# First attention of a fused block: queries and keys from raw rows in plain f32, value weights applied to the key sum

## The edit

The rows of the first attention are transposed as they came (`turn-0`), copied once (`xa`), and multiplied in plain f32 with query and key weights only (`qk`, 256 columns for each tile). The mean is taken out by the weights: `centre-0` multiplies them by the identity minus 1/128 on TensorE, and `wa` copies them to SBUF. The factor 1/std enters as the scale of Exp and Relu (`exps`, `relus`; three of the eight `relus` are on VectorE). Queries come out by rows and are transposed behind elu+1 (`qT`). Values are not made: `rx` on GpSimd scales the raw rows, `acc` sums keys times those, and the sum is copied (`kx`), transposed and copied (`kxt`) and multiplied with the value weights (`kvm`) before `diag`. The steps `norm`, `q`, `kv`, `q_exp`, `kv_exp`, `q_phi`, `k_phi`, `hi` and `lo` of the first attention and the split of its weights go. The identity is loaded behind the first rows, heads, projection weights and bias behind the other weights. TensorE's warm-up has 7 products where it had 16. The clearing of `vnext` and `ids` move to a later place on GpSimd, and the four lists are in a new order throughout. Removed lines outside the lists are left out below.

```diff
-WARM_UP = 16
+WARM_UP = 7
...
     "pe": """
-turn-0-0 kv-0-0 turn-0-1 kv-0-1 q-0 kv-1-0 kv-1-1 turn-0-2 q-1 acc-0 turn-0-3 kv-2-0 kv-2-1 q-2 kv-3-0 kv-3-1 acc-1
-q-3 acc-2 acc-3 centre-1 ao-0 centre-2 ao-1 at-0 pr-0 at-1 turn-1-0 ao-2 f1-0-0 turn-1-1 f1-0-1 pr-1 f1-0-2 f1-0-3
-at-2 f1-1-0 f1-1-1 f2-0-0 f2-0-1 pr-2 turn-1-2 f1-1-2 f1-1-3 ao-3 turn-1-3 f1-2-0 f1-2-1 f2-1-0 f1-2-2 f1-2-3 f2-1-1
...
+turn-0-0 centre-0 turn-0-1 qk-0 qk-1 turn-0-2 turn-0-3 qk-2 qk-3 qk-4 qk-5 acc-0 qk-6 acc-1 qk-7 qT-0 acc-2 qT-1 acc-3
+qT-2 kxt qT-3 kvm ao-0 ao-1 centre-1 at-0 centre-2 pr-0 at-1 turn-1-0 ao-2 pr-1 f1-0-0 f1-0-1 turn-1-1 f1-0-2 f1-0-3
+at-2 f1-1-0 f1-1-1 f2-0-0 f2-0-1 pr-2 turn-1-2 f1-1-2 f1-1-3 ao-3 f1-2-0 turn-1-3 f1-2-1 f1-2-2 at-3 f1-2-3 f2-1-0
...
     "act": """
-w_hi-0 hi-0-0 kv_exp-0-0 hi-0-1 kv_exp-0-1 q_exp-0 kv_exp-1-0 hi-0-2 kv_exp-1-1 q_exp-1 hi-0-3 kv_exp-2-0 kv_exp-2-1
-q_exp-2 kv_exp-3-0 kv_exp-3-1 q_exp-3 w_hi-1 w_hi-2 aT_copy-0 hi-1-0 aT_copy-1 relu-0-0 hi-1-1 relu-0-1 sq-0-0 sq-0-1
...
+xa-0 wa-0 xa-1 exps-0 relus-0 exps-1 relus-1 exps-2 xa-3 relus-3 exps-3 exps-4 wa-1 exps-5 relus-5 exps-6 relus-7
+exps-7 qT-0 qT-1 kxt qT-2 qT-3 w_hi-1 aT_copy-0 w_hi-2 aT_copy-1 hi-1-0 relu-0-0 relu-0-1 hi-1-1 relu-0-2 relu-0-3
...
     "dve": """
-stats-0-0 stats-0-1 norm-0-0 stats-0-2 lo-0-0 norm-0-1 stats-0-3 lo-0-1 k_phi-0-0 norm-0-2 k_phi-0-1 norm-0-3 lo-0-2
-k_phi-1-0 q_phi-0 k_phi-1-1 lo-0-3 k_phi-2-0 k_phi-2-1 k_phi-3-0 k_phi-3-1 q_phi-1 q_phi-2 diag q_phi-3 heads-0 w_lo-1
-heads-1 w_lo-2 x1-0 stats-1-0 lo-1-0 heads-2 lo-1-1 x1-1 sq-0-2 stats-1-1 stats-1-2 y-0 spike-0-0 spike-0-1 x1-2
...
+stats-0-0 stats-0-1 stats-0-2 stats-0-3 xa-2 phi-0 phi-1 relus-2 phi-2 phi-3 relus-4 phi-4 phi-5 relus-6 phi-6 phi-7
+kx ks diag heads-0 heads-1 w_lo-1 w_lo-2 x1-0 lo-1-0 heads-2 sq-0-1 lo-1-1 sq-0-2 x1-1 stats-1-0 stats-1-1 y-0 sq-1-0
...
     "pool": """
-vnext_zero ids centre rstd-0-0 rstd-0-1 w_lo-0 rstd-0-2 bias-0 rstd-0-3 rstd-1-0 bias-1 bias-2 sq-1-1 rstd-1-1
...
+centre rstd-0-0 rstd-0-1 rstd-0-2 rstd-0-3 rx-0 rx-1 bias-0 rx-2 rx-3 bias-1 bias-2 sq-0-0 rstd-1-0 rstd-1-1 lo-1-3
+ids rstd-1-2 vnext_zero rstd-1-3 bias-3 rstd-2-0 sq-3-1 rstd-1-4 rstd-2-1 sq-4-2 lo-2-2 rstd-2-2 lo-3-0 sq-5-0
...
+        xa = sb("xa", 2, W)
+        wa = sb("wa", 3 * C)
+        kx = sb("kx", C)
+        kxt = sb("kxt", C)
...
+        phi = sb("phi", T, 2, C)
...
+        qphi = vnext[:].rearrange("p t c -> p (t c)")
...
+        def copy_rows(eng, copy, g):
+            eng.wait_ge(x0T_ready, g + 1)
+            if g >= 2:
+                eng.wait_ge(qk_ready, 2 * (g - 1))
+            copy(xa[:, g % 2, :], (MB, H1)[g % 2][:]).then_inc(*one(done["xa", g]))
+        def copy_weights(eng, copy, k):
+            eng.wait_ge(centred[0], 1)
+            a, b = ((0, 2 * C), (2 * C, 3 * C))[k]
+            copy(wa[:, a:b], O[:, a:b]).then_inc(*one(done["wa", k]))
+        def copy_sums(eng, copy):
+            eng.wait_ge(sum_ready, 1)
+            copy(kx[:], H0[:, 0:C]).then_inc(*one(done["kx",]))
+        def copy_sumsT(eng, copy):
+            eng.wait_ge(kxt_ready, 1)
+            copy(kxt[:], H1[:, 0:C]).then_inc(*one(done["kxt",]))
+        def copy_qT(eng, copy, g):
+            eng.wait_ge(qphiT_ready, g + 1)
+            copy(qphi[:, W * g:W * g + W], (O, MB)[g % 2][:]).then_inc(*one(done["qT", g]))
+        def pair_bank(n):
+            return (S0, S1, P0, P1)[n % 4]
+        def relus_wait(eng, n):
+            eng.wait_ge(rstd_ready[0], n // 2 + 1)
+            eng.wait_ge(qk_ready, n + 1)
+            if n >= 2:
+                eng.wait_ge(phi_ready, n - 1)
...
+                if g == 0:
+                    sp.dma_start(id_sb[:], ident).then_inc(id_in, 16)
+            for dst, src, arrived in ((RAW[1], w_fc, wf_in), (RAW[2], w_rope, wr_in),
                                       (wd[:].rearrange("p m c -> p (m c)"), w_down, wd_in),
...
+                                      (heads_sb[:], heads, small_in), (wp[:], w_proj, small_in),
+                                      (bias[:], b_proj.partition_broadcast(P), small_in), (mask_sb[:], mask, mask_in)):
...
+                elif step[0] == "rx":
+                    g = step[1]
+                    pool.wait_ge(rstd_ready[0], g + 1)
+                    pool.wait_ge(x_in[g], 16)
+                    nc.gpsimd.tensor_tensor(
+                        vone[:, TG * g:TG * g + TG, 0:C], xs[:, TG * g:TG * g + TG, :],
+                        rstd[:, 0, TG * g:TG * g + TG].unsqueeze(2).to_broadcast([P, TG, C]),
+                        ALU.mult).then_inc(rx_ready, 1)
...
+                    pool.wait_ge(ao_ready, G)
                     nc.gpsimd.memset(vnext[:], 0.0).then_inc(vnext_zero, 1)
...
             act.dma_start(RAW[0], w_qkv).then_inc(wa_in, 16)
...
+                elif step[0] == "exps":
+                    n = step[1]
+                    act.wait_ge(rstd_ready[0], n // 2 + 1)
+                    act.wait_ge(qk_ready, n + 1)
                     if n >= 2:
...
+                        act.wait_ge(phi_ready, n - 1)
+                    for t in range(2):
+                        o = 2 * C * t
+                        last = nc.scalar.activation(ebuf[:, n % 2, o:o + 2 * C], pair_bank(n)[:, o:o + 2 * C], ACT.Exp,
+                                                    scale=rstd[:, 0, 2 * n + t:2 * n + t + 1])
+                    last.then_inc(ek_ready, 1)
+                elif step[0] == "relus":
+                    n = step[1]
+                    relus_wait(act, n)
+                    for t in range(2):
+                        o = 2 * C * t
+                        last = nc.scalar.activation(rbuf[:, n % 2, o:o + 2 * C], pair_bank(n)[:, o:o + 2 * C], ACT.Relu,
+                                                    scale=rstd[:, 0, 2 * n + t:2 * n + t + 1])
+                    last.then_inc(*one(done["relus", n]))
...
+                elif step[0] == "relus":
+                    n = step[1]
+                    relus_wait(dve, n)
+                    dve.wait_ge(ek_ready, n + 1)
+                    for t in range(2):
+                        o = 2 * C * t
+                        last = nc.vector.tensor_scalar(rbuf[:, n % 2, o:o + 2 * C], pair_bank(n)[:, o:o + 2 * C],
+                                                       rstd[:, 0, 2 * n + t:2 * n + t + 1], 0.0, ALU.mult, ALU.max)
+                    last.then_inc(*one(done["relus", n]))
+                elif step[0] == "phi":
+                    n = step[1]
+                    dve.wait_ge(ek_ready, n + 1)
+                    dve.wait_ge(*done["relus", n])
                     nc.vector.scalar_tensor_tensor(
...
+                        out=flat[:, W * n:W * n + W], in0=ebuf[:, n % 2, :], scalar=1.0, in1=rbuf[:, n % 2, :],
+                        op0=ALU.min, op1=ALU.add).then_inc(phi_ready, 1)
+                elif step[0] == "ks":
+                    dve.wait_ge(small_in, 48)
+                    dve.wait_ge(*done["kx",])
+                    nc.vector.tensor_scalar(bd[:, C:C + HEADS], heads_sb[:, C:C + HEADS], H0[:, C:C + 1], None,
+                                            ALU.mult).then_inc(ks_ready, 1)
                 elif step[0] == "diag":
 
                     dve.wait_ge(small_in, 48)
...
+                    dve.wait_ge(kvm_ready, 1)
+                    nc.vector.tensor_tensor(bd[:, 0:C], H0[:, 3 * C:4 * C], heads_sb[:, 0:C],
                                             ALU.mult).then_inc(diag_ready, 1)
...
                 if step[0] == "centre":
 
                     k = step[1]
...
+                    bank = (O, H1, MB)[k]
+                    if k == 0:
                         pe.wait_ge(centre_ready, 1)
                     pe.wait_ge((wa_in, wf_in, wr_in)[k], 16)
                     claim(bank)
                     nc.tensor.matmul(bank[:, 0:WEIGHTS[k][1]], centre[:], RAW[k], start=True, stop=True).then_inc(
                         centred[k], 1)
...
+                    reader[bank.name] = (w_lo[k], 1) if k else done["wa", 1]
+                elif step[0] == "turn" and step[1] == 0:
+                    g = step[2]
+                    bank = (MB, H1)[g % 2]
+                    pe.wait_ge(x_in[g], 16)
+                    claim(bank)
+                    for t in range(TG):
+                        last = nc.tensor.transpose(bank[:, C * t:C * t + C], xs[:, TG * g + t, :], id_sb[:])
+                    last.then_inc(x0T_ready, 1)
+                    reader[bank.name] = done["xa", g]
...
+                elif step[0] == "qk":
+                    n = step[1]
+                    g = n // 2
+                    bank = pair_bank(n)
+                    pe.wait_ge(*done["xa", g])
+                    pe.wait_ge(*done["wa", 0])
                     claim(bank)
                     for t in range(2):
...
+                        o = C * (2 * (n % 2) + t)
+                        last = nc.tensor.matmul(bank[:, 2 * C * t:2 * C * t + 2 * C], xa[:, g % 2, o:o + C],
```

(147 more changed lines are left out.)

166 lines of the change are left out of this document (31 added, 135 removed).

## What the kernel has to compute

```python
x = L0_attn_a_x                                            # (1, 2048, 128)
x = x + attn_a(layernorm(x), Wqkv, Wproj, bproj)           # the change acts here
x = x + ffn(layernorm(x), W_fc, W_proj)
x = x + attn_b(layernorm(x), Wq, Wk, Wv)                   # causal softmax attention
x = x + ffn(layernorm(x), W_fc, W_proj)

def attn_a(x, Wqkv, Wproj, bproj):                         # 16 heads of 8
    q, k, v = split(einsum('btc,ec->bte', x, Wqkv))
    q, k = elu(q) + 1, elu(k) + 1
    kv = einsum('bnhd,bnhm->bhdm', k, v)
    k_sum = k.sum(axis=1)
    out = einsum('bnhd,bhdm->bnhm', q, kv)
    out = out / (einsum('bnhd,bhd->bnh', q, k_sum) + 1e-6)[..., None]
    return einsum('btc,oc->bto', out, Wproj) + bproj
```

## Where the time went without the edit

| | kernel before |
|---|---|
| time, median of 3 runs (lowest to highest) | 193.72 us (193.69 to 195.14) |
| span of the profiled execution | 191.4 us |
| busy: PE, DVE, ACT, POOL | 176.8, 148.2, 115.2, 48.5 us |
| PE busy in the first 8 us, 8 to 12, 12 to 16 us | 5.38 (all warm-up), 1.60, 3.70 us |
| granted TensorE clock, 8 to 12, 12 to 16, 16 to 20 us | 0.96, 0.61, 1.00 |
| PE busy 16 to 28, 28 to 32, 32 to 36 us | all of it, 3.19, 3.63 us |
| ACT busy 16 to 24 us | all of it |
| first statistics of rows (they wait for the rows' transfer) | 4.15 us |
| first `rstd` ready, last `rstd` ready | 6.9, 14.9 us |
| share of the chain that ended last: PE, DVE, ACT | 52%, 9%, 2% |

### Profiler output for the unedited kernel

How to read it: one execution, slowest core, us unless ns; L and a number is a source line. 1 busy time by engine, 2 the same in 40 slices (tenths; PEclk the granted TensorE clock), 3 DMA queues, 4 the chain that set the end, 5 groups by cost and what they waited for, 6 DMA issues and landing times.

```text
span 191.4 us, 3938 instructions
## 1 busy us (share of the span) xinstructions
PE 176.8 (92%) x1265; PEld 158.5 (83%) x1268; DVE 148.2 (77%) x465; ACT 115.2 (60%) x270; POOL 48.5 (25%) x74
## 2 busy tenths in 40 slices
PE   7569997999999989889999999999999999999971
PEld 2259986998979968878988999999989989999960
DVE  1888569878578987998997787595959399945984
ACT  2239962757858898767798583175657046755340
POOL 8861000757528040023207000640000200031020
PEclk9979999999999999999999999999999999999997
DMA  5990000000000110300000000000000001100100
GB/s 171 274 298 13 3 2 0 0 3 0 0 3 2 59 53 6 110 0 0 4 2 0 3 0 0 3 0 0 7 0 0 0 3 55 55 3 0 56 28 27
DMA packets 9825, 5.96 MB, mean 31 GB/s; under 512 B 447, under 2 KB 9422, under 8 KB 9806
## 3 DMA queue, kind: packets, MB, share of 16 engines
q1 hardware_dynamic: 9086, 5.25, 9.2%
q10 hardware_dynamic: 720, 0.47, 1.0%
HBM read 4.66 MB, written 1.05 MB: 30 GB/s over the span
## 4 chain that ended last, share of the span: by engine, by line
PE 52%; DVE 9%; issue 4%; ACT 2%; DVEq 0%; ACTq 0%
PE bank_o L1127 15%; PE bank_m L1054 8%; PE bank_p L1115 7%; PE bank_s L922 5%; PE bank_s L924 5%; PE bank_s L923 4%; PE bank_h L922 2%; PE bank_h L924 2%; PE bank_h L923 2%; DVE rot L825 1%; PE bank_m L954 1%; PE bank_p L1090 1%; DVE stat L695 1%; PE bank_h L1035 1%; DVE ql L848 1%
## 5 line engine op out<-in xcount | busy, mean ns | idle before, releaser
L1127 PE MATMUL bank_o<-vone,pt 128*128 128x128 f32 x272 | 34.9, 274 | 0.0
L1127 PEld LDWEIGHTS bank_o<-vone,pt 128*128 128x128 f32 x272 | 33.4, 191 | 0.9
L1054 PE MATMUL bank_m<-wd,hid 128*128 128x128 f32 x256 | 32.3, 276 | 1.0 <-DVE hid L841 0.9
L1054 PEld LDWEIGHTS bank_m<-wd,hid 128*128 128x128 f32 x256 | 30.6, 192 | 2.0 <-DVE hid L841 1.3
L616 ACT ACTIVATE relu<-bank_h 128x512 f32<-128x512 f32 (+2 forms) x44 | 20.7, 484 | 10.4 <-PE bank_h L924 6.8
L684 ACT COPY pt<-bank_p 128x512 f32<-128x512 f32 (+3 forms) x29 | 15.0, 521 | 13.5 <-PE bank_p L1115 12.3
L476 POOL TENSOR_SCALAR veps<-mom 128x4 f32<-128x4 f32 (+2 forms) x19 | 5.2, 275 | 64.0 <-DVE mom L699 63.8
L804 DVE SCALAR_TENSOR_TENSOR spiked<-y,spiked 128x512 bf16<-128x512 f32 (+2 forms) x34 | 18.0, 529 | 0.6
L516 POOL TENSOR_TENSOR hid<-relu 128x512 f32<-128x512 f32 (+2 forms) x11 | 9.1, 843 | 36.3 <-ACT relu L616 36.3
L922 PE MATMUL bank_s<-kh,qh 128*128 128x512 f32 (+3 forms) x43 | 17.6, 410 | 0.3 <-DVE kl L848 0.2
L695 DVE BATCH_NORM_STATS2 stat<-xs 128x6 f32<-128x128 f32 x64 | 14.1, 280 | 3.5 <-DMA xs<-in_x 3.3
(11 more groups left out here) (146 smaller groups left out, 423.6 us busy)
## 6 DMA issues: line engine op xcount, KB each, us to landing
xs<-in_x SPq DMA_DIRECT2D x4, 256.0 KB, 5.2
cos_sb<-in_cos SPq DMA_DIRECT2D x4, 256.0 KB, 4.7
sin_sb<-in_sin SPq DMA_DIRECT2D x4, 256.0 KB, 5.4
out_x<-xs SPq DMA_DIRECT2D x3, 256.0 KB, 2.3
mask_sb<-in_mask SPq DMA_DIRECT2D x1, 320.0 KB, 8.0
w_fc_sb<-in_w_fc SPq DMA_DIRECT2D x1, 256.0 KB, 7.7
wd<-in_w_down SPq DMA_DIRECT2D x1, 256.0 KB, 7.8
hid<-in_w_qkv ACTq DMA_DIRECT2D x1, 192.0 KB, 3.6
```

Of the source, the lines that this page charges most:

```text
L1054: last = nc.tensor.matmul(MB[:, C * t:C * t + C], hid[:, j % 2, m, P * t:P * t + P], wd[:, m, :], start=(m == 0), stop=(m == M - 1))
L1127: last = nc.tensor.matmul(O[:, C * (i % TG):C * (i % TG) + C], pt[:, n % 3, P * b:P * b + P], v[:, k, :], start=(k == 0), stop=(k == i))
```

## Expected

TensorE, almost without a gap from 16 us on, was taken to set the end. `ao` 3.6 us earlier, less `centre-1` (0.86 us) moving behind it, partly into gaps, gave about 3.3 us net: 190.4 us, range 187.5 to 192.9.

## Timing with the edit

The kernel now needs 1.6% more time.

The changed kernel takes 197.03 us (median of 4 runs, 196.28 to 197.71), the kernel before 193.70 us on the same chip. The ratio is 1.0159, with a 95% interval of 1.0102 to 1.0215: slower by about 3 us, where 3.3 us less was forecast. The span of the profiled execution is 195.7 us (before: 191.4 us). Single runs of either kernel spread by 1.4 to 1.7 us, so the 4.3 us between these two executions is more than the 3.3 us between the medians.

The account below looks back on a forecast made before the run.

Parts of the forecast that it names:

- the reordering: Steps behind the first attention: their new order was counted as nothing in the gain.
- the earlier start of `ao`: End of the first attention: `ao` was to start at about 23.5 us, 3.6 us earlier than 27.12 us.
- GpSimd's scaling of the rows: First attention: four `rx` at 1272 ns behind the last `rstd` were to end near 16 us.
- The start of the first product: First attention on TensorE: estimated at 6.5 us, where it had waited until 10.20 us for normalization and split.
- Centring: `centre-0` on TensorE in the first attention: priced at about 0.6 us.
- f32 query and key product: First attention on TensorE: sixteen products of half the 512 width were priced at 6.9 us.
- the chain of copies: Ahead of `ao`: sum, copy, transpose, copy, product and mask were to add an estimated 2.5 us.
- The rival that named the time: First attention: clock stays at half, half of 14 us doubled, about 197 us; slower by over 1% had chance 0.07.

## Afterwards

### Why the prediction was wrong

**The main cause: the new order of everything behind the first attention, with some steps on other engines, costs about 4.0 us by itself.** The prediction counted the reordering as nothing, and that step failed. With the steps from the first `ao` on put back in the order and on the engines of the kernel before, and the new first attention kept, the kernel took 191.92 us in place of 197.03 (0.9914 and 1.0159 times the kernel before on the same chip). With the old first attention and the new order it took 198.19 us (1.0239 times). In all traces with the old order the last product starts 159.0 to 159.2 us behind the first `ao`; in all with the new order throughout, 163.0 to 163.2 us. The prediction gave no reason for that zero, although the four lists of steps changed throughout, and started from TensorE being nearly without a gap. That is no protection: its product records overlap (a 128x256 product of 0.28 us stands every 0.12 us), so a product that starts 0.1 us late need leave no idle time in the profile. TensorE's weight loads took the same time behind 36 us (135.2 and 135.4 us), while its products' time grew from 147.3 to 150.3 us for nearly the same number of products. The Trainium skill's page "Perfetto Trace Analysis" (section "Identifying the Most-Contended Engine") says that the matmul busy share is not a good measure of how close a kernel is to its limit, and to take the weight loads' share and the share of peak arithmetic instead. This trace agrees on the busy share.

How the order costs it is only partly known. The loss is spread: putting the old order back from 80 us or from 110 us on left 1.6 and 3.2 of the 4.0 us. VectorE was busy for 8.1 us more behind 36 us. Of that, 3.4 us are copies of transposed scores, 17 where it had 11, and some of its operations with two inputs in SBUF became longer. The groups by line of VectorE from 36 us on, before:

```profile
L857 DVE COPY pt<-bank_p 128x512 f32<-128x512 f32 (+2 forms) x11 | 6.7, 610 | 2.1 <-PE bank_o L1127 1.2 <-PE bank_p L1115 0.9
...
L907 DVE SCALAR_TENSOR_TENSOR xs<-osb,rsum,xs 128x128 f32<-128x128 f32 x15 | 5.3, 354 | 0.5
```

and after:

```profile
L914 DVE COPY pt<-bank_p 128x512 f32<-128x512 f32 (+2 forms) x17 | 10.1, 600 | 4.0 <-PE bank_p L1190 3.7
...
L964 DVE SCALAR_TENSOR_TENSOR xs<-osb,rsum,xs 128x128 f32<-128x128 f32 x15 | 7.0, 466 | 0.5
```

The longer operations stand beside GpSimd's. In the changed kernel three of the 15 additions to `xs` take 0.75 to 1.02 us in place of 0.35, and one product with `cos_sb` 2.29 in place of 1.22; all four lie between 84 and 125 us and begin 0.4 to 1.0 us behind the start of a GpSimd operation that is still running. They cost VectorE 2.8 us. Every trace with the new order throughout has these four, and no trace with the old order throughout, or from 80 us on, has one. This is the second cause, below, at work a second time.

That VectorE's load or these waits are what delays TensorE was not shown, and 1.6 us are lost ahead of all four. The lists of the engines depend on one another, and which engine's list matters, or whether it is the order or the move of steps to other engines, was not tried.

**The second cause: the earlier start of `ao` never came, because VectorE waits for GpSimd.** The prediction had the first `ao` at 23.5 us, 3.6 us earlier; it started at 27.13 us, as before. It priced GpSimd's scaling of the rows at 1272 ns each and ended it near 16 us, and took for granted that it runs beside VectorE. It took 1390 ns each and ended at 18.0 us, and VectorE waited for it and for the bias steps behind it. These are lines of VectorE (DVE) and GpSimd (POOL) in the timeline of the changed kernel:

```profile
11.32 2.54 POOL L543 TENSOR_TENSOR vone<-xs,rstd 128x512 f32<-128x512 f32 x2
...
12.89 0.88 DVE L784 TENSOR_SCALAR rbuf<-bank_p,rstd 128x256 f32<-128x256 f32 x2
13.83 1.27 POOL L536 TENSOR_TENSOR xs<-xs,bias 128x512 f32<-128x512 f32 x1
13.87 3.23 DVE L792 SCALAR_TENSOR_TENSOR phi<-ebuf,rbuf 128x512 f32<-128x512 f32 x2
15.06 2.94 POOL L543 TENSOR_TENSOR vone<-xs,rstd 128x512 f32<-128x512 f32 x2
...
17.96 2.94 POOL L536 TENSOR_TENSOR xs<-xs,bias 128x512 f32<-128x512 f32 x2
17.99 3.46 DVE L792 SCALAR_TENSOR_TENSOR phi<-ebuf,rbuf 128x512 f32<-128x512 f32 x2
```

An elu+1 step (`phi`) reads two tiles in SBUF and takes 0.68 us alone. When GpSimd begins 0.03 to 0.04 us ahead of it with an operation on SBUF, a pair of them takes 3.2 to 3.5 us. The Relu on VectorE, whose tile lies in PSUM, takes 0.86 to 0.88 us a pair, with GpSimd busy or idle. The eight elu+1 take 9.6 us in place of 5.4 (eight times 0.68); each `acc` waits for two of them, and TensorE's `acc` waits 3.0 us in all. With GpSimd's scaling and bias cut to 8 of 128 columns each elu+1 took 0.68 to 0.74 us, the first `ao` started at 24.79 us, and the kernel took 194.40 us. The Trainium skill's page "SBUF — State Buffer" (section "Who interferes with whom") says that a VectorE instruction with two SBUF inputs contends with a GpSimd instruction that reads SBUF, that the shared ports are an exclusive lock and the order of issue decides who blocks, and that a VectorE instruction with at most one SBUF input doesn't contend, unless it runs in a mode that uses both ports. These lines agree.

A single input in SBUF is no safeguard. The normalization of the kernel before reads one tile in SBUF, and the trace of that kernel already showed the wait: four pieces took 1.11 us with GpSimd idle, and 2.18 us when a bias step began 0.56 us behind their start.

```profile
10.07 2.18 DVE L717 TENSOR_SCALAR xn<-xs,mom,rstd 128x128 f32<-128x128 f32 x4
...
10.63 1.27 POOL L492 TENSOR_TENSOR xs<-xs,bias 128x512 f32<-128x512 f32 x1
...
15.01 1.11 DVE L717 TENSOR_SCALAR xn<-xs,mom,rstd 128x128 f32<-128x128 f32 x4
```

By the traces the order accounts for 4.0 us and the wait for GpSimd for 2.3 us of the 6.6 us between the forecast and the measured time.

**The start of the first product.** It was to start at 6.5 us, as soon as raw rows are transposed and copied, and started at 7.79 us. The rows were ready when forecast (their copy ran from 5.99 to 6.58 us); the product waited for the centred weights, whose copy ended at 7.65 us. Centring was priced at 0.6 us and took 1.49 us. The forecast had 17.0 us from there to `ao`; with the GpSimd work cut it was 16.6 us (8.21 to 24.79), and 19.3 us in the changed kernel.

**What was right.** Four tiles of the f32 query and key product take 1.73 us (10.47 to 12.20), so sixteen would take 6.9 us, as priced. From the end of the last `acc` (23.91 + 1.16) to `ao` it is 2.1 us, with 2.5 estimated for the chain of copies. With the old order put back and most of GpSimd's work left out the kernel took 189.83 us, near the 190.4 us forecast; as that kernel does less, this is no proof of the sum. With the order alone put back it is 191.92 us: the new first attention by itself, GpSimd's waits included, is worth about 0.9% (ratio 0.9914).

**The rival that named the time.** The way to slower that the prediction named, a halved clock over the first attention, put the time at about 197 us, and 197.03 us were measured, but by another way: that they meet is chance. The granted clock in the changed kernel's profile is 1.00 from start to 36 us. The first work on TensorE behind the warm-up was slow even so: four transposes took 1.12 us at 4.84 us and 0.60 us later, and the centring product 1.49 us at 5.75 us, where one of the same size took 0.81 us at 30.60 us. That is as long as at the lower level (in the kernel before four transposes took 1.12 us at 12.30 us, with the clock granted at 0.50), although the rows read 1.00. The change had also cut the warm-up from 16 products to 7, which ended ahead of 4.84 us; no run tried it with 16, so whether that slowed the start stays open.

### What to carry to other kernels

A new order for the engines' lists is a change of its own: time it with the old code, and the new code with the old order, before a gain or a loss is put down to the code. When an operation is given to GpSimd because it is idle, look at what VectorE does in that stretch: here its steps with two SBUF inputs, and a normalization with one, waited for GpSimd, and where the next engine waits for those steps, both must be counted on the path. In a stage that TensorE fills, compare the time between two marks in its timeline, not its busy share.

### What the hardware showed that was not expected

The wait of TensorE for elu+1 can cost a second time, through its clock. In the profiled execution with the old order from 80 us on, windows of 2 us from 18 us on (columns: PE, PEld, DVE, ACT, POOL busy, granted clock, DMA share, GB/s) read:

```profile
18.00:20.00 2.00, 2.00 (x15) 1.85 (x16) 1.90 (x3) 1.53 (x4) 2.00 (x3) 1.00 0.00 0
20.00:22.00 2.00, 0.36 (x4) 0.12 (x2) 2.00 (x2) 0.84 (x2) 1.64 (x1) 1.00 0.00 0
22.00:24.00 2.00, 1.76 (x10) 1.76 (x11) 1.76 (x5) 1.69 (x5) 0.00 (x0) 0.66 0.01 4
24.00:26.00 2.00, 2.00 (x10) 1.78 (x10) 0.60 (x1) 0.94 (x2) 0.00 (x0) 0.50 0.04 12
26.00:28.00 2.00, 2.00 (x15) 1.50 (x14) 0.53 (x2) 0.77 (x3) 0.00 (x0) 0.98 0.00 0
```

TensorE was idle for 1.89 us, and behind that the granted clock fell to 0.50, the 1.2 GHz level of 2.4 GHz, until about 26 us. An `acc` of eight products took 1.82 us there, and 1.16 us in the changed kernel, and the first `ao` started at 28.53 us, against 27.24 us in the run with the old order from 110 us on, whose lists are the same up to there (its first product had started 0.7 us earlier). The profiles of that run and of the changed kernel have an idle time of the same 1.89 us in that place and keep 1.00, so the fall comes in some executions only.
